# Attention phase of a fused transformer kernel: the causal rows' statistics, centring and turning one step up in the first row

## What was changed

Four places move up by one step of the first row. VectorE takes the statistics of c1 after the maximum of step 2 (it was 3) and centres after that of step 4 (it was 5). TensorE turns the centred row over in step 6 (it was 7), which also puts it ahead of step 7 and of the routing's count `r_count` of step 7; before, it followed them. ScalarE moves the turned row to SBUF after the exponential of step 6 (it was 7). The first product `c_qk` stays at step 9.

```diff
@@ scalar, first row
-                    if c1 and n == 7:
+                    if c1 and n == 6:
                         c_xt(t, 1)
@@ vector, first row
-                    if c1 and n == 3:
+                    if c1 and n == 2:
                         c_stats(t, 1)
-                    if c1 and n == 5:
+                    if c1 and n == 4:
                         c_center(t, 1, xh[:].unsqueeze(1), 3)
@@ tensor, first row
+                    if c1 and n == 6:
+                        turn_over(xh, t, "c_xt", 1, lambda: passed(pe, CD1, "xh", t, 1))
                     if t.on(3) and n == 7:
                         r_count(t, 3)
-                    if c1 and n == 7:
-                        turn_over(xh, t, "c_xt", 1, lambda: passed(pe, CD1, "xh", t, 1))
                     if c1 and n == 9:
                         c_qk(t, 1, 0)
```

## What the kernel has to compute

```python
x = x + xattn(ctx, layernorm(x), b, seq_len)      # cross attention over ctx ("x" in the kernel)
# L0_ffn, on layernorm(x):
nx  = layernorm(x, ln1_w, ln1_b)
q, k, v = split(nx @ Wqkv + bqkv)                 # causal attention ("c" in the kernel)
x   = x + softmax(causal(q k^T / 4)) v @ Wo + bo
nx2 = layernorm(x, ln2_w, ln2_b)
x   = x + moe_ffn(nx2, top 2 of 8 experts)        # the expert phase
x   = x + depool(...) ;  x = x + fp8_ffn(x)       # the last phase
```

## The kernel as it stood

| | |
|---|---|
| median of 3 runs | 1580.97 us (1580.28 to 1586.5) |
| profiled execution, its own time | 1584.15 us |
| its span | 1582.5 us |
| PE / DVE / ACT / POOL busy | 86% / 68% / 46% / 33% of the span |
| granted TensorE clock, mean of the span | 0.925 |
| the same in 150-250, 250-350, ... 650-750 us | 1.00, 0.95, 1.00, 0.90, 1.00, 0.95 |
| PE busy in each of these 100 us | 92.3 to 95.3 us |

### One profiled run, no edit

How to read it: one execution, slowest core, us unless ns; L and a number is a source line. 1 busy time by engine, 2 the same in 40 slices (tenths; PEclk the granted TensorE clock), 3 DMA queues, 4 the chain that set the end, 5 groups by cost and what they waited for, 6 DMA issues and landing times. The chain is left out here.

```text
span 1582.5 us, 40679 instructions
## 1 busy us (share of the span) xinstructions
PE 1367.5 (86%) x12368; PEld 915.0 (58%) x12385; DVE 1075.3 (68%) x2885; ACT 720.1 (46%) x1429; POOL 520.4 (33%) x652
## 2 busy tenths in 40 slices
PE   1789999999999999999999369999999999957775
PEld 1245554555545455454544257788888888835554
DVE  3677787777877778777744266665664545548886
ACT  1455665656656556555542044434434434312332
POOL 4312324323233333433221134444430000056662
PEclk9999999899989999899986579999999999968887
DMA  2522222022221222124000043333321111033341
GB/s 81 180 81 81 94 81 82 25 93 93 77 71 37 93 87 78 35 78 139 22 6 17 29 139 101 97 104 100 97 86 46 46 46 43 32 100 110 100 118 57
DMA packets 99309, 121.98 MB, mean 77 GB/s; under 512 B 9635, under 2 KB 86835, under 8 KB 99254
## 3 DMA queue, kind: packets, MB, share of 16 engines
q1 hardware_dynamic: 78470, 79.56, 15.9%
q0 software_dynamic: 10176, 31.47, 6.8%
q10 hardware_dynamic: 10608, 10.23, 1.9%
HBM read 56.70 MB, written 64.52 MB: 77 GB/s over the span
## 5 line engine op out<-in xcount | busy, mean ns | idle before, releaser
L455 ACT ACTIVATE prob<-s 128x512 f32<-128x512 f32 (+1 forms) x512 | 273.0, 545 | 230.5 <-PE s L906 120.2
L1404 DVE CAST hid_h<-hf 128x256 bf16<-128x256 f32 x312 | 109.8, 353 | 156.2 <-ACT hf L1340 154.0
L598 DVE TENSOR_REDUCE negm_x<-s 128x2 f32<-128x512 f32 x256 | 170.7, 682 | 61.5 <-PE s L876 58.8
L598 DVE TENSOR_REDUCE negm_c<-s 128x2 f32<-128x256 f32 (+1 forms) x256 | 138.2, 549 | 66.8 <-PE s L878 64.3
L1461 PE MATMUL hb<-nx_h,w_h 128*128 128x256 bf16 x624 | 171.2, 274 | 11.2 <-ACT hf L1340 6.7
L1340 ACT ACTIVATE hf<-hb,b 128x256 f32<-128x256 f32 x312 | 135.4, 474 | 96.9 <-PE hb L1461 77.7
L1476 PE MATMUL yb<-w_h,hid_h 128*128 x624 | 170.0, 272 | 8.4 <-DVE hid_l L1407 7.7
L1461 PE MATMUL hb<-nx_l,w_h 128*128 128x256 bf16 x624 | 171.0, 274 | 0.0
L1461 PE MATMUL hb<-nx_h,w_l 128*128 128x256 bf16 x624 | 170.9, 274 | 0.0
L1476 PE MATMUL yb<-w_h,hid_l 128*128 x624 | 170.0, 272 | 0.0
L1476 PE MATMUL yb<-w_l,hid_h 128*128 x624 | 170.0, 272 | 0.0
(11 more groups left out here) (287 smaller groups left out, 2928.5 us busy)
## 6 DMA issues: line engine op xcount, KB each, us to landing
xs<-empty SPq DMA_DIRECT2D x143, 256.0 KB, 4.0
wf<-in_fc POOLq DMA_DIRECT2D x28, 512.0 KB, 4.3
xt<-xs SPq DMA_DIRECT2D x39, 256.0 KB, 2.7
ys<-yt ACTq DMA_DIRECT2D x39, 256.0 KB, 2.2
ctxb<-in_ctx SPq DMA_DIRECT2D x16, 512.0 KB, 4.2
res<-in_x SPq DMA_DIRECT2D x16, 256.0 KB, 2.8
u_d<-uo SPq DMA_DIRECT2D x16, 256.0 KB, 2.3
u<-u_d SPq DMA_DIRECT2D x16, 256.0 KB, 2.8
```

The lines of the kernel that those rows point to most:

```text
L455: act.activation(prob[:, n % NPT, :, lo:S], s2[n % 2][:, :, lo:S], ACT.Exp).then_inc(p_full, 1)
L598: v.tensor_reduce(negm[k][:, qq, h0:h0 + 3:2], s1[n % 2][:, :, 0:keys], AX.X, ALU.max, negate=True).then_inc(s1_free, 1)
L1404: v.tensor_copy(hid[0][:, f, :], hf[:, f % NH, :]).then_inc(s_hi, 1)
```

## Expected

The prediction took TensorE to bound the attention phase; a new wait of 0.9 us, paid 16 times, at most 14 us, partly made up to about 8 us, gave 1581 + 8 = 1589 us, between 1579 and 1597.

## Measured

The edit cost 0.8% of the run time.

The changed kernel takes 1594.3 us (median of 10 runs, 1588.34 to 1605.04) against 1582.03 us before (10 runs, 1579.61 to 1586.5). The ratio is 1.008, 95% interval 1.0056 to 1.0104: slower by 12.7 us (0.0080 x 1582.03; the medians differ by 12.3). The profiled execution took 1588.34 us, the shortest of the ten, and its span is 1586.5 us.

What follows compares the result with a forecast made beforehand.

Steps and rivals of the forecast that it cites:

- TensorE sets the pace: Attention phase: TensorE is busy over 92 us of each 100.
- An earlier turned row shortens no wait that is there: Attention phase: in 700 us first products waited 0.6 us for the evacuated row, transposes 0.2 us for the centred one.
- The row comes 0.8 us sooner, the transposes would stand 1.8 us sooner, so TensorE waits 0.9 us: Turn at full clock: centred row at about 365.05, step 6's scores end at about 364.15; TensorE waits 0.9 us between.
- That the transposes' new place opens the wait: Behind step 6's scores, transposes no longer follow step 7, its value product and the routing count: 1.8 us earlier.
- The chain from statistics to centred row can't be compressed by starting sooner: Statistics to centred row takes 3.84 us, over GpSimd's power, for which VectorE already waits 0.35 us.
- The statistics ahead of the maximum of step 3 cost a little: On VectorE, statistics ahead of step 3's maximum delay the score buffers a little, within the same time.
- Of at most 14 us some comes back, so 8 us: Wait paid once per batch row, 16 times, at most 14 us; ScalarE and VectorE catching up leaves about 8 us.
- The part on turns with a long low clock: In turns that fall into a lower granted clock, TensorE comes later and waits less; no separate size given.
- The named way to be not slower, that the wait replaces small waits in steps 7 to 10: TensorE's wait merely replaces small waits for maxima and exponentials there; time stays at about 1581 us; no separate chance.

## Looking back

### Why the prediction was right, and where its steps missed

The prediction was slower by about 8 us, to 1589 us; the kernel became slower by 12.7 us, to 1594.3 us. The main cause is the place of VectorE's centring. One step earlier it comes when GpSimd's power is not yet ready, so VectorE waits 0.37 us, works 0.73 us, and only then TensorE gets what it needs, first the row for the transposes and then the maximum of step 5 for the scores of step 7. TensorE, which sets the pace, stands still for 0.89 us in a turn. With the statistics moved alone the kernel took 0.9942 of the time before; with the centring moved as well, and nothing else, 1.0167. With the whole change and the statistics yet one step earlier, so that the power is ready in time, it took 1.0018.

- **TensorE sets the pace: right. An earlier turned row shortens no wait that is there: wrong.** The list of waits shows 0.2 us in 700 for the centred row, but it hides a wait: before the change the transposes started 0.13 us behind the complete row in turns at full clock, the same distance as where a wait is listed. With the statistics moved alone the row came sooner, the transposes started 0.22 us behind the count's last products in place of 0.45, and a turn at full clock took 48.7 us in place of 49.0.
- **The row comes 0.8 us sooner, the transposes would stand 1.8 us sooner, so TensorE waits 0.9 us: right.** The trace after shows 0.89 us, and a turn at full clock went from 49.0 to 49.8 or 49.9 us. That it fits to 0.01 us is luck: the row came 0.9 us sooner, counted from the sum x1, and the 0.13 us from the row to the transposes, which the sum left out, made up for it. With the transposes moved up without the row the wait was 1.82 us and the kernel took 1637.01 us.
- **That the transposes' new place opens the wait: only half of it.** This step left out that the centring at step 4 stands ahead of the maximum of step 5. With VectorE's two moves and the transposes left where they were, TensorE still stood still, 1.21 us ahead of step 7, and the kernel took 1604.48 us, more than with the whole change. Given the earlier centring, the earlier transposes fill part of that gap and make the loss smaller.
- **The chain from statistics to centred row can't be compressed by starting sooner: its length was right, but it can be started sooner by itself.** It took 3.84 us before and 3.82 us after (369.57 to 373.39). With the statistics moved one step further ahead, and the centring not, VectorE's wait for the power is gone, the row is complete 5.9 us behind the sum x1 in place of 6.6, and TensorE's wait falls to 0.43 us; the kernel then takes 1.0018 of the time before (0.9987 to 1.0049). VectorE's work between statistics and centring has to last as long as GpSimd's part; the change moved both by one step and kept it too short.
- **The statistics ahead of the maximum of step 3 cost a little: the wrong sign in sum.** They cost 0.19 us at step 5, but moved alone they take away VectorE's wait of 0.35 us for the power, and the kernel is faster by 0.6% (0.9942, interval 0.9906 to 0.9977).
- **Of at most 14 us some comes back, so 8 us: mis-sized.** 12.7 us is nearly the whole. A turn at full clock became longer by 0.8 or 0.9 us, so nothing of its wait came back within it. And three turns of the profile after lost about one more microsecond (50.9 to 51.1 us); in them the granted clock fell right behind the wait, in one to 0.53 for 3.4 us. The part on turns with a long low clock was right: TensorE's idle time in them was 2.8 us before and 1.9 to 2.8 us after. But two of the four took 52.7 and 53.5 us in place of 51.9, since the clock was low for longer.
- **The named way to be not slower, that the wait replaces small waits in steps 7 to 10: did not happen.** Idle time in a turn at full clock grew by the whole 0.9 us.

What stays open is how much of the 12.7 us is the clock's. The waits of TensorE for the centred row sum to 8.7 us in the whole profile after and 0.9 before; the two smaller waits for VectorE that are new in its list (the maxima ahead of the scores, and the routing's `hot`) add 2.4 us in 700. Over the fifteen turns of the two profiles TensorE's idle time grew by 5.7 us (51.1 to 56.8) and its busy time by 10.7 us (683.2 to 693.9) with no work added, so in this pair more of the turns' 16.4 us is products at the lower clock than standing still. But turns with a low clock fall differently from execution to execution, and each kernel has one profile. The attempt to hold the clock up by filling the wait did not settle it, since the clock then fell elsewhere.

### What to carry to other kernels

When a producer chain crosses engines (VectorE, GpSimd, VectorE), move its first half alone: the first half earlier hides the other engine's latency, the second half earlier puts an in-order engine's wait ahead of work that the pacing engine needs. Before moving an operation on an engine with free time, look up which later instruction of that engine releases the busiest one, and whether the moved operation would stand ahead of it, waiting. A term "some of it comes back" needs a row that shows idle time to take it from. And a list of waits can leave one out: compare the distance from producer to consumer with the distance where a wait is listed (here 0.13 us in both).

### What the runs showed of the hardware

The granted clock fell behind short waits, in between long stretches of full clock: in the changed kernel in three of the seven turns with a wait of 0.89 or 0.90 us, in one of them to 0.53 for 3.4 us, and not at all in the other four; near 0.5 for some 10 us behind 1.82 us, with the transposes moved up without VectorE's moves, where TensorE was busy 49.5 us of a turn in place of 45.5 with the same products. It also fell where no such wait stood ahead, with the wait filled. At the lower level, 1.2 GHz, the score products showed 0.39 to 0.42 us in place of 0.28. The Trainium skill, "TensorE: Matmul & The Clock Gate", section "A second HAM failure mode: psum-queue depth-cycling", tells of a kernel whose frequent short idle times between groups of matrix products let the clock swing between its two levels. The changed kernel's trace agrees in that the clock fell and rose within a turn that has no wait above 0.9 us in this stage; that such a wait is the cause is not shown by the runs.

Moving the statistics, two kinds of VectorE instructions of 0.73 and 0.25 us, one place up took 0.6% off the whole kernel, and moving the centring one place up on top of it cost 2.2% (1.0167 less 0.9942).
